# A state-space convolution and two feed-forward layers on eight cores: its Toeplitz rows read from two DRAM copies, and work ahead of it rearranged

## The edit

- `kern` holds two copies (`COPIES`) of the four heads' rows; `k_f` is copied out of PSUM twice by one instruction and written by one transfer. The reads take even partitions from the first copy and odd ones from the second.
- The fillers read 512 columns instead of 256, and there are about half as many.
- ScalarE's queue issues x ahead of slot 0, and slot 0 is not touched ahead of the sine.
- Of slot 0 VectorE scales the gate half, ScalarE the up half (before, ScalarE both). Slot 1's down part moves from ahead of the reads into the loop, and with it every later one by one iteration: iteration c now prepares that of slot c + 1.
- The last head's masks stand in another order.

```diff
+COPIES = 2
-SCALED_FIRST = 4
+HALVES_BY_ACT = (0, BY_ACT + 1)
-BUSY_RATES, BUSY_H, BUSY_THETA, BUSY_TABLES = 12, 13, 9, 9
-BUSY_WRITE, BUSY_READ, BUSY_MASK, BUSY_TAIL, BUSY_STEP = 20, 56, 4, 11, 3
+BUSY_RATES, BUSY_H, BUSY_THETA, BUSY_TABLES = 6, 6, 5, 4
+BUSY_WRITE, BUSY_READ, BUSY_MASK, BUSY_TAIL, BUSY_STEP = 10, 30, 3, 11, 3
...
-    kern = nc.dram_tensor("kern", [HPC, KROW], F32, kind="Internal").ap()
+    kern = nc.dram_tensor("kern", [COPIES * HPC, KROW], F32, kind="Internal").ap()
...
-            sp.dma_start(kern[:, P - 1:KROW].rearrange("h (a b) -> a h b", b=NB), k_f[:]).then_inc(kern_in, 16)
+            sp.dma_start(kern[:, P - 1:KROW].rearrange("h (a b) -> a h b", b=NB),
+                         k_f[:].rearrange("a r (h b) -> a (r h) b", b=NB)).then_inc(kern_in, 16)
...
                 sp.dma_start(t_raw[:, h, at], bass.AP(tensor=kern.tensor, offset=h * KROW + at.start,
-                                                      ap=[[1, P], [1, at.stop - at.start]])).then_inc(in_t[i], 16)
+                                                      ap=[[COPIES, P // COPIES], [HPC * KROW + 1, COPIES], [1, at.stop - at.start]])).then_inc(in_t[i], 16)
...
-            pool.memset(junk[:, 0, 0:TOK], 0.0).then_inc(filler_set, 1)
+            pool.memset(junk[:, 0], 0.0).then_inc(filler_set, 1)
...
-                    pe.matmul(IDLE[:, 0:TOK], junk[:, 0, 0:P], junk[:, 0, 0:TOK], start=True, stop=True)
+                    pe.matmul(IDLE[:], junk[:, 0, 0:P], junk[:, 0], start=True, stop=True)
...
-            early_slot(0)
             act.dma_start(x_r[:], x_rev).then_inc(in_xr, 16)
-            for n in range(1, EARLY):
+            for n in range(EARLY):
                 early_slot(n)
...
-            act.wait_ge(in_sc, 16)
-            loaded(0)
-            scaled_part(0, gate_up_blocks[:SCALED_FIRST])
             act.wait_ge(theta_ready, 1)
             act.activation(trig[:], theta[:], ACT.Sin, scale=TWO_PI).then_inc(trig_ready, 1)
             act.wait_ge(in_xr, 16)
             act.activation(a_hi[:], x_r[:], ACT.Copy).then_inc(xr_hi, 1)
-            scaled_part(0, gate_up_blocks[SCALED_FIRST:])
+            act.wait_ge(in_sc, 16)
+            loaded(0)
+            scaled_part(0, gate_up_blocks[KB:]).then_inc(w_half_scaled, 1)
+            high_part(0, 0)
             scaled_part(0, down_blocks).then_inc(w_dn_scaled, 1)
-            high_part(0, 0)
             high_part(0, 1)
...
             high_part(BY_ACT, 0)
-            scaled_part(BY_ACT, down_blocks).then_inc(w_dn_scaled, 1)
-            high_part(BY_ACT, 1)
...
-                if n - 1 < SLOT_A:
-                    scaled_part(n - 1, down_blocks).then_inc(w_dn_scaled, 1)
-                    high_part(n - 1, 1)
+                if c + 1 < SLOT_A:
+                    scaled_part(c + 1, down_blocks).then_inc(w_dn_scaled, 1)
+                    high_part(c + 1, 1)
...
-            dve.tensor_copy(k_f[:], PK[0:NA, 0:HPC * NB].rearrange("a (h b) -> a h b", b=NB)).then_inc(kf_ready, 1)
+            dve.tensor_copy(k_f[:], bc(PK[0:NA, 0:HPC * NB], 1, COPIES)).then_inc(kf_ready, 1)
+            dve.wait_ge(in_sc, 16)
+            scale_half(0, 0)
             dve.wait_ge(xr_hi, 1)
             dve.tensor_tensor(a_lo[:], x_r[:], a_hi[:].bitcast(F32), ALU.subtract).then_inc(xr_lo, 1)
-            dve.wait_ge(in_sc, 16)
...
-            low_part(BY_ACT, 1)
...
-            step(masked_sums(HPC - 1, y_hi, lower))
-            n_lower = step(masked_sums(HPC - 1, y_f, lower))
-            step(masked_sums(HPC - 1, y_hi, upper))
-            n_upper = step(masked_sums(HPC - 1, y_f, upper))
+            step(masked_sums(HPC - 1, y_f, lower))
+            n_lower = step(masked_sums(HPC - 1, y_hi, lower))
+            step(masked_sums(HPC - 1, y_f, upper))
             after(n_lower)
             mask_low(HPC - 1, lower).then_inc(y_split, 1)
+            n_upper = step(masked_sums(HPC - 1, y_hi, upper))
             after(n_upper)
             mask_low(HPC - 1, upper).then_inc(y_split, 1)
...
-                if c + LEAD - 1 < SLOT_A:
-                    low_part(c + LEAD - 1, 1)
+                if c + 1 < SLOT_A:
+                    low_part(c + 1, 1)
```

More of the change, by code:

```diff
@@ L141, in build @@
         y_hi, y_lo = (first_layer.enter_context(nc.sbuf_tensor(n, [P, KB, TOK], F32R)) for n in ("y_hi", "y_lo"))
+    with ExitStack() as tables:
+        k_f = tables.enter_context(nc.sbuf_tensor("k_f", [NA, COPIES, HPC * NB], F32))
     w_t = sb("w_t", [P, KB, L])
@@ L167, in build @@
     drow, dm, onehot = sb("drow", [1, HPC]), sb("dm", [1, HPC, NB]), sb("onehot", [1, NA])
-    k_f = sb("k_f", [NA, HPC, NB])
-    zeros = sb("zeros", [HPC, P - 1])
+    zeros = sb("zeros", [COPIES * HPC, P - 1])
     len_i, len_f, cmask = sb("len_i", [P, BATCH], I32), sb("len_f", [P, BATCH]), sb("cmask", [P, KB, BATCH])
@@ L592, in high_part @@
                 if n < SLOT_A:
-                    if part or n < BY_ACT:
+                    if part:
                         act.wait_ge(w_dn_scaled, n + 1)
                     else:
-                        if n == BY_ACT + 1:
-                            act.wait_ge(w_half_scaled, 1)
-                        act.wait_ge(w_scaled, 2 * (n - BY_ACT + 1) - (n > BY_ACT))
+                        if n in HALVES_BY_ACT:
+                            act.wait_ge(w_half_scaled, HALVES_BY_ACT.index(n) + 1)
+                        act.wait_ge(w_scaled, 2 * (n + 1) - sum(m <= n for m in HALVES_BY_ACT))
                 act.activation(high(n, cols), raw(n, cols), ACT.Copy).then_inc(w_hi_done[part], 1)
```

## The program it belongs to

```python
x = x + ffn0(conv(x, log_dt, C, log_A_real, A_imag, D, length), w1, w3, w2)
x = x + ffn1(lora_ffn(x, W_gate, W_up, W_down, A_*, B_*, index), W, b)

def conv(u, ...):
    K = 2 * real(einsum('hn,hnl->hl', Ct, exp(dtA * l)))   # one kernel of 512 lags per head
    y = causal_convolution(u, K) + u * D[:, None]          # by FFT in the reference
    return y * (arange(512) < length[b])
def ffn0(x, ...):                                          # 512 -> 1792 -> 512
    return (silu(x @ w1.T) * (x @ w3.T)) @ w2.T            # weights in 128 x 128 blocks with a scale each
```

## Where the time went without the edit

| what | value |
|---|---|
| median of 3 runs | 181.94 us (181.75 to 182.37) |
| the profiled execution | 181.99 us |
| its span, slowest core (core 1) | 180.4 us |
| spans of all cores | 177.8 to 180.4 us |
| TensorE busy in core 1 | 171.0 us (95%) |
| VectorE, ScalarE, GpSimd busy | 128.3, 112.4, 4.4 us |
| moved by DMA | 30.01 MB |

### Profiler output for the unedited kernel

How to read it: one execution, slowest core, us unless ns; L and a number is a source line. 1 busy time by engine, 2 the same in 40 slices (tenths; PEclk the granted TensorE clock), 3 DMA queues, 4 the chain that set the end, 5 groups by cost and what they waited for, 6 DMA issues and landing times.

```text
span 180.4 us, 3911 instructions; the slowest of 8 cores (177.8 to 180.4 us)
## 1 busy us (share of the span) xinstructions
PE 171.0 (95%) x1337; PEld 161.0 (89%) x1337; DVE 128.3 (71%) x265; ACT 112.4 (62%) x231; POOL 4.4 (2%) x24
## 2 busy tenths in 40 slices
PE   6768998999999999999999999999999999999992
PEld 3437897999999999999999999999999999998872
DVE  3965778589999988855389966696666677114584
ACT  3646971679999778877474965526654857324362
POOL 2240000000000000000000000000000000000000
PEclk9996999999999999999999999999999999999999
DMA  1553947999965556687299997634730000000003
GB/s 16 167 186 135 68 170 236 271 316 343 298 253 173 179 176 232 243 284 262 61 349 310 256 353 278 237 120 171 262 122 0 0 0 5 0 0 0 0 4 116
DMA packets 6301, 30.01 MB, mean 166 GB/s; under 512 B 1290, under 2 KB 1546, under 8 KB 4618
## 3 DMA queue, kind: packets, MB, share of 16 engines
q1 hardware_dynamic: 5850, 27.66, 47.7%
q10 hardware_dynamic: 432, 2.10, 3.4%
HBM read 29.22 MB, written 0.53 MB: 165 GB/s over the span
## 4 chain that ended last, share of the span: by engine, by line
PE 84%; DMA 5%; DVE 4%; ACT 3%; issue 2%; POOL 0%; DVEq 0%; ACTq 0%; POOLq 0%
PE bank L357 25%; PE bank L358 25%; PE bank L359 25%; PE bank L368 5%; DMA w_raw<-w 5%; PE bank L401 2%; ACT L607 1%; ACT w_raw L582 1%; PE bank L384 1%; DVE y_f L959 1%; ACT v_f L739 0%; PE bank L547 0%; DVE y_lo L967 0%; ACT y_b L743 0%; ACT junk L725 0%
## 5 line engine op out<-in xcount | busy, mean ns | idle before, releaser
L812 DVE TENSOR_TENSOR w_low<-w_raw,w_high 128x1024 fp32r<-128x1024 f32 (+3 forms) x54 | 59.6, 1118 | 16.0 <-ACT w_high L599 15.5
L599 ACT ACTIVATE w_high<-w_raw 128x1024 fp32r<-128x1024 f32 (+3 forms) x54 | 50.9, 969 | 7.5 <-PE bank L359 3.4
L357 PE MATMUL bank<-y_hi,w_high 128*128 128x256 f32 x112 | 31.6, 282 | 0.8 <-DVE y_lo L967 0.8
L359 PE MATMUL bank<-y_hi,w_low 128*128 128x256 f32 x112 | 31.5, 281 | 0.0
L358 PE MATMUL bank<-y_lo,w_high 128*128 128x256 f32 x112 | 31.5, 281 | 0.0
L357 PE MATMUL bank<-a_hi,w_high 128*128 128x256 f32 x104 | 29.3, 282 | 0.0
L358 PE MATMUL bank<-a_lo,w_high 128*128 128x256 f32 x104 | 29.2, 281 | 0.0
L359 PE MATMUL bank<-a_hi,w_low 128*128 128x256 f32 x104 | 29.1, 280 | 0.0
L582 ACT ACTIVATE w_raw<-w_raw,scale 128x128 f32<-128x128 f32 x68 | 21.5, 388 | 4.2 <-DMA w_raw<-w 4.2
L665 ACT ACTIVATE h_hi<-act_f 128x256 fp32r<-128x256 f32 x25 | 10.3, 411 | 20.6 <-DVE act_f L998 20.6
L357 PEld LDWEIGHTS bank<-y_hi,w_high 128*128 128x128 f32 x112 | 21.1, 189 | 1.1 <-issue 1.1
(11 more groups left out here) (172 smaller groups left out, 295.3 us busy)
## 6 DMA issues: line engine op xcount, KB each, us to landing
w_raw<-w SPq DMA_DIRECT2D x11, 1152.0 KB, 6.1
w_raw<-w SPq DMA_DIRECT2D x12, 768.0 KB, 6.5
w_raw<-w ACTq DMA_DIRECT2D x2, 768.0 KB, 10.9
t_raw<-kern SPq DMA_DIRECT2D x4, 256.0 KB, 6.7
w_raw<-wa SPq DMA_DIRECT2D x1, 1024.0 KB, 5.3
w_t<-wq SPq DMA_DIRECT2D x1, 1024.0 KB, 12.2
x_r<-x_rev ACTq DMA_DIRECT2D x1, 512.0 KB, 11.8
x_n<-x_nat SPq DMA_DIRECT2D x1, 512.0 KB, 16.5
```

The costliest lines, as they stand in the source:

```text
L357: pe.matmul(out_ap, st_hi, mv_hi, start=start, stop=False, skip_group_check=True)
L359: return pe.matmul(out_ap, st_lo, mv_hi, start=False, stop=stop, skip_group_check=True)
L599: act.activation(high(n, cols), raw(n, cols), ACT.Copy).then_inc(w_hi_done[part], 1)
L812: dve.tensor_tensor(low(n, cols), raw(n, cols), high(n, cols).bitcast(F32), ALU.subtract).then_inc(w_lo_done[part], 1)
```

## On the chip

Change in run time: -0.43%.

The changed kernel takes 181.52 us (median of 20 runs, 180.52 to 182.56), the kernel before 182.16 in 20 runs beside them. The ratio is 0.9957, 95% interval 0.9937 to 0.9977: 0.43% faster, where 0.7% was forecast. The profiled execution took 181.42 us; its slowest core is core 0 with 179.9, so 1.52 us lie around the span. In some executions the cores of one die (0 to 3 or 4 to 7) show a lower granted clock and take some per cent longer; medians are of all executions, and ratios and means over several executions of those without this.

What follows compares the result with a forecast made beforehand. Bound: the slowest core's serial path to L357, then its work behind it, with fillers holding the start. Fillers' end 22.7 + 7.03 - 0.2 = 29.5; + 149.07 + 0.4 = 179.0; + 1.59 + 0.1 = 180.7 us; range 180.0 to 181.9.

Steps and rivals of the forecast that it cites:

- the rival in which the copies do not speed up the read: Toeplitz reads no faster, first head rounded at 23.45, L357 at 30.3, time 181.4 to 181.9 us; chance 0.26.
- The sixteen products at 12.86 in all cores: With slot 0 after x, L384 starts at 12.86 everywhere, a gain of 1.16 us in core 1, 0.34 in core 7.
- the clock rival: Early fillers' end or a 2 us gap ahead of the convolution drops the clock to 0.50: 182.4 us; chance 0.07.
- The write as before, 0 more: Write of k_f to DRAM: 128 pieces instead of 64 add 0 to 1.94 us to 1.94; 0 taken.
- one of the signs of being wrong: Listed sign against the forecast: the write of k_f to DRAM taking above 2.2 us.
- Fillers as the bound: Ahead of the convolution: thirty 512-column fillers at 0.219 us take 6.6 and end at 22.7, bounding the start once reads are faster.
- Reads sooner by 0.75: Toeplitz reads: a first landing 0.75 us sooner suffices, more is worth nothing; chance of that or more 0.52.
- Masks 0.2 less: Last head's masks: one operation moves behind the low part that L357 waits for, saving 0.2 us.
- A new gap of 0.4 at chunk 13: End of the feed-forward loop: slot 13's down part delays h_lo, 0.4 us (0 to 0.6); no gap had chance 0.10.
- Later slots: Slots 2 to 7 requested earlier if reads are faster, removing waits like core 7's 0.54 us for h_lo.
- Spread of 0.1 among eight: Added to the summed time for spread among the eight cores: 0.1 us, 180.6 to 180.7.

Runs made afterwards that it cites:

- experiment 1: The changed kernel with one copy of kern (COPIES = 1), all else as changed: 181.70 us, ratio 0.9975 to the kernel before.
- experiment 2: The changed kernel with the down parts in their old place (slot c + 2's in iteration c, slot 1's ahead of the loop): 181.21 us, ratio 0.9956.
- experiment 9: The changed kernel with slots 2 to 7 requested after two heads and slot 13's down scaling one iteration earlier: 185.37 us, ratio 0.9946 to the kernel before.
- Experiment 5: The changed kernel with SP requesting slots 2 to 7 after two of the four Toeplitz heads, not all four: 183.18 us, ratio 0.9978 to the kernel before.
- 6: The changed kernel with chunk 0's h_lo ahead of slot 4's half in VectorE's queue: 183.77 us, ratio 0.9996 to the kernel before.
- 3: The changed kernel with 24 instead of 30 fillers while the rows are read: 181.85 us, ratio 0.9995 to the kernel before.
- experiment 4: The kernel before with x issued ahead of slot 0 and slot 0 not scaled ahead of the sine: 181.63 us, ratio 0.9993.
- 7: The kernel before with the change's 512-column fillers alone: 183.79 us, ratio 1.0015.
- 8: The kernel before with the two copies alone (kern, k_f and the reads as in the change): 183.34 us, ratio 0.9988.

## Looking back

### Why the prediction was right in sign and off in size

The forecast was 180.7 us and the median is 181.52. That is nearer to the 181.7 of the rival in which the copies do not speed up the read, but it did not come about in that rival's way: there the layer starts at 30.3, here it starts at 29.29 and loses the time behind its start.

*The sixteen products at 12.86 in all cores:* right in seven, 12.80 to 13.00. Core 6 started at 13.95, because `par` came a microsecond late; that is another cause than slot 0, and the earlier trace rows doesn't show it. The granted clock was 1.00 in all cores behind it, so the clock rival falls.

*The write as before, 0 more:* missed a little. The copy out of PSUM grew by 0.13 (0.14 taken), but from issue of the write to that of the reads it is 1.63 to 2.45 us where it was 1.48 to 2.03. That lay inside the bounds, but one of the signs of being wrong is there: the write takes 2.37 us to its landing in core 2, and 2.2 was the limit. The ten fillers then ended early and TensorE waited 0.51 in core 0.

*Fillers as the bound:* right, and a little too long in the sum. They start 0.216 us apart (0.219 taken), and the convolution's first product starts 6.28 us behind the first of the thirty, right behind the start of the last, where 6.6 was taken. (Core 0 shows 29 of them, as one record is missing.) So the convolution starts at 22.36 and not at 22.7. TensorE waits for `t_hi` in no core, and the layer starts at 28.88 to 29.98, core 0 at 29.29, against 29.5. The figure weighed in the prediction (the Trainium skill, TensorE: Matmul & The Clock Gate, Back-to-back issue gap: about 131 ns a matmul in a sustained stream) is not met by these rows; by that rule, the trace disagrees. The 216 ns that the prediction gives beside it, for a matmul alone, is what they show.

*Reads sooner by 0.75:* right for the first head, which is all that the convolution's start needed, but only half of it is the copies' doing: of the 2.1 us in the mean of the cores, 1.1 are there with one copy too (experiment 1). The last read takes 5.95 us from its issue to its landing in the mean of the cores, 6.41 with one copy and 6.80 before. It is issued 0.84 us later than before, so it lands no sooner. The pair's 403 GB/s lie above the old 261 and below what the same pair streams as weights. The Trainium skill, HBM Reference, Specifications (TRN2), which the prediction cites as Access, gives about 358 GB/s to each core when both stream. The weights' rows of before (399 and 387) lie above it, and these reads stay at 43% and 70% of it.

*Masks 0.2 less:* right in itself; VectorE's timeline in core 0 has the low part at once behind the third of the masks. Before, four stood ahead of it and not five. From the convolution's first product to the layer's first it is 6.93 us in core 0, though, where 7.03 - 0.2 = 6.83 was taken. So part of the good match of the start is luck: the fillers were taken 0.3 too long and this stretch 0.1 too short.
```profile
28.47 0.28 DVE L958 TENSOR_TENSOR y_hi<-bank,cmask 128x128 fp32r<-128x128 f32 x1
28.67 0.28 DVE L958 TENSOR_TENSOR y_f<-bank,cmask 128x128 f32<-128x128 f32 x1
28.86 0.28 DVE L966 TENSOR_TENSOR y_lo<-y_f,y_hi 128x128 fp32r<-128x128 f32 x1
```

*A new gap of 0.4 at chunk 13:* right, 0.24 to 0.55, and it goes when the down parts stand where they stood (experiment 2) or the last scaling stands one iteration earlier (experiment 9).

*Later slots:* this is the step that failed. The prediction said that slots 2 to 7 are "requested when the last Toeplitz row is in, so earlier if the reads are faster", that it "removes waits like core 7's 0.54 for h_lo", and expected the last request before 22. It took the first head's landing for the last one's. The last was in at 24.1 as before, since the last read is issued 0.84 later in the mean (18.06 against 17.22): the four issues take 0.6 longer and the write and the copy 0.2. Meanwhile the layer started sooner in the slow cores, and later slots cost up to 0.83. In core 0 that is nearly all of the 0.90 us by which its layer exceeds the forecast, which has the 0.40 in it. Experiment 5 takes it away by the request alone, 6 shows that another order in VectorE's queue only moves it, and 3 that a further gain at the start is handed back while it stands.

In the sum: start -0.21, layer +0.90, tail +0.24 (its cause stays open; the tails of the eight cores of before differ by 0.36 among themselves), around the span -0.07. That is 0.86; the forecast had 0.14 of it as spread and rounding, so the profiled run's 181.42 is 0.72 above 180.7.

*Spread of 0.1 among eight:* too small. Over the 20 runs the average core takes 179.05 and the slowest of eight 179.93. In 32 runs of the kernel before, beside experiments 1 to 4, these are 178.71 and 180.32. On that same chip they are 178.73 and 179.91 without the second copy (experiment 1), and 178.60 and 179.76 without the moved down parts (experiment 2). So these versions leave the average core where it was and bring the slowest of eight forward by 0.4 to 0.6.

*Which part earns the gain* stays open. Alone, x first gives 0.9993, the fillers 1.0015, the copies 0.9988, and all but the copies 0.9975, and every one of these intervals holds 1. All but the moved down parts gives 0.9956, which keeps the gain. The new split of slot 0 and the order of the masks were not tried alone. What the traces show fits this: a core is late for slot 0 ahead of the sine, for its first head, or for a slot of weights, and the time is the worst of eight. A part that removes one cause leaves the others to set the maximum. Only the first of them is shown to go with one part (x first, experiment 4 against 7 and 8).

### What to carry to other kernels

When a stage is to start sooner, list what is requested by events that do not move, and read how far ahead of their first use they land: that lead shrinks by all that is gained. For a group of transfers, follow the last one, with the time of its issue on the queue, not the first. Where the time is the slowest of eight cores, look for each core's own reason to be late, and expect that single parts can show little until all of them are gone.

### What was unexpected of the hardware

The issue of one read with a three-level access pattern took 0.61 us on SP's queue, and 2.55 for four, where the two-level form took 1.75 for four (core 0 of experiment 1). Two cores that read their own rows of a small DRAM tensor at once did not share evenly: between 17.5 and 20.5 us 226 and 35, or 40 and 283 GB/s with one copy, 154 and 249 with two. Over all profiles the weaker core of a pair gets 25% of what the pair draws with one copy (20 pairs) and 43% with two (36 pairs), so two copies made the sharing more even. The sum of a pair is 318 GB/s in the mean with one copy and 354 with two. Which of the pair is short goes with the time of its requests: the core that issued its first read earlier drew more in 18 of the 20 pairs and in 28 of the 36, in part because the other one's reads begin inside the stretch. Whether the order of the requests is the cause was not tried. On the second and third chip the granted clock was 0.88 to 0.96 between 90 and 130 us, where it was 1.00 in all cores on the first. From the `a_hi` product to the end, the cores took 89.6 to 91.8 us on the second and 88.5 to 89.2 on the first: more than all that the change moves.
